# Attention and expert layer on one core: the projection's weights rounded at another step, and the first loads reordered

### What does this kernel compute?

```python
def attention(q, k, v, Wc, bc):
    scores = einsum('bghsd,bgtd->bghst', qh, kh) / sqrt(32)
    out = einsum('bghst,bgtd->bghsd', softmax(scores), vh)
    return out.reshape(b, s, 512) @ Wc.T + bc

x = x + tanh(g_xattn[0]) * attention(layernorm(x), ctx, ctx, Wc, bc)
x = x + tanh(g_ffn[0]) * ffn(layernorm(x))
```

### Which lines change?

The rounding of `wc` and its remainder move from step 1 to step 3 in the loops of ScalarE and VectorE; the tanh of the gates and the scaling of the bias stay in step 1. The load of block 1 of `x` is issued ahead of the gates and the bias, those of blocks 2 and 3 ahead of the projection's weights. The router's weights get a semaphore of their own.

```diff
             load_x(0)
             load_keys(0)
+            load_x(1)
             with nc.allow_non_contiguous_dma(reason="the gates"):
                 sp.dma_start(tanh_g[:, 0:1], g_xattn...).then_inc(loaded, 16)
                 sp.dma_start(tanh_g[:, 1:2], g_ffn...).then_inc(loaded, 16)
                 sp.dma_start(bias_out, bc...).then_inc(loaded, 16)
-            load_x(1)
             load_keys(1)
+            load_x(2)
+            load_x(3)
             sp.dma_start(wc, wc_t.rearrange("(j p) n -> p j n", p=P)).then_inc(wc_loaded, 16)
-            load_x(2)
             sp.dma_start(values, ctx.rearrange("(b p) d -> p b d", p=P)).then_inc(ctx_loaded, 16)
             with nc.allow_non_contiguous_dma(reason="the gates"):
                 sp.wait_ge(gates_zeroed, 1)
-                sp.dma_start(gates[:, :, 0:E], gate_t...).then_inc(loaded, 16)
-                sp.dma_start(gates[:, :, E:E + 1], sgate_t...).then_inc(loaded, 16)
-            load_x(3)
+                sp.dma_start(gates[:, :, 0:E], gate_t...).then_inc(gates_loaded, 16)
+                sp.dma_start(gates[:, :, E:E + 1], sgate_t...).then_inc(gates_loaded, 16)
...
                 if b == QUAD - 1:
-                    pe.wait_ge(loaded, 16 * 5)
+                    pe.wait_ge(gates_loaded, 16 * 2)
...
                 if i == 1:
+                    act.wait_ge(loaded, 16 * 3)
+                    nc.scalar.activation(tanh_g[:, :], tanh_g[:, :], ACT.Tanh).then_inc(gates_tanh, 1)
+                if i == 3:
                     act.wait_ge(wc_loaded, 16)
                     nc.scalar.activation(wc_high[:, :, :], wc, ACT.Copy).then_inc(wc_highs, 1)
-                    act.wait_ge(loaded, 16 * 3)
-                    nc.scalar.activation(tanh_g[:, :], tanh_g[:, :], ACT.Tanh).then_inc(gates_tanh, 1)
...
                 if i == 1:
+                    dve.wait_ge(gates_tanh, 1)
+                    nc.vector.tensor_scalar(bias_out, bias_out, tanh_g[:, 0:1], None, ALU.mult).then_inc(bias_scaled, 1)
+                if i == 3:
                     dve.wait_ge(wc_highs, 1)
                     nc.vector.tensor_tensor(wc_low[:, :, :], wc, wc_high[:, :, :].bitcast(F32),
                                             ALU.subtract).then_inc(wc_lows, 1)
-                    dve.wait_ge(gates_tanh, 1)
-                    nc.vector.tensor_scalar(bias_out, bias_out, tanh_g[:, 0:1], None, ALU.mult).then_inc(bias_scaled, 1)
```

More of the change, by code:

```diff
@@ L176, in flamingo_block @@
         loaded = sem("loaded")
+        gates_loaded = sem("gates_loaded")
         wc_loaded = sem("wc_loaded")
@@ L259, in _ @@
                 sp.wait_ge(gates_zeroed, 1)
-                sp.dma_start(gates[:, :, 0:E], gate_t.rearrange("(c p) e -> p c e", p=P)).then_inc(loaded, 16)
-                sp.dma_start(gates[:, :, E:E + 1], sgate_t.rearrange("(c p) e -> p c e", p=P)).then_inc(loaded, 16)
-            load_x(3)
+                sp.dma_start(gates[:, :, 0:E], gate_t.rearrange("(c p) e -> p c e", p=P)).then_inc(gates_loaded, 16)
+                sp.dma_start(gates[:, :, E:E + 1], sgate_t.rearrange("(c p) e -> p c e", p=P)).then_inc(gates_loaded, 16)
             for i in range(2, B + 5):
```

### What does the profiler show before the change?

One profiled execution on the slowest core, in us unless ns is written; L12 is line 12 of the kernel. 1 busy time (PEld: TensorE's weight loads), 2 busy tenths in 40 slices (PEclk: granted clock), 3 DMA queues, 4 the chain that ended last, 5 costly groups with the idle time before them and its releaser, 6 DMA issues.

```text
span 484.8 us, 8503 instructions
## 1 busy us (share of the span) xinstructions
PE 438.9 (91%) x2622; PEld 313.6 (65%) x2622; DVE 286.7 (59%) x659; ACT 209.6 (43%) x745; POOL 181.8 (38%) x206
## 2 busy tenths in 40 slices
PE   2179899899999897989999999999999999999997
PEld 2156566666656654443777777777777578888885
DVE  2558998998998835971333333333333677856513
ACT  1487998899799804000222222222222532212111
POOL 2267577667757500020233323332230077740000
PEclk9999999999999998999999999999999999999999
DMA  6616352233220107928345555455453258760202
GB/s 190 180 45 203 110 190 67 80 91 96 72 82 22 46 23 281 434 72 361 114 155 166 173 161 163 159 172 174 152 159 125 87 153 274 240 201 1 87 0 87
DMA packets 27529, 68.46 MB, mean 141 GB/s; under 512 B 5280, under 2 KB 5280, under 8 KB 27232
## 3 DMA queue, kind: packets, MB, share of 16 engines
q1 hardware_dynamic: 21168, 47.23, 27.5%
q0 software_dynamic: 6320, 20.71, 15.5%
HBM read 47.22 MB, written 20.71 MB: 140 GB/s over the span
## 4 chain that ended last, share of the span: by engine, by line
PE 72%; DVE 12%; ACT 8%; issue 4%; DMA 1%; SPq 1%; DVEq 0%; POOL 0%; ACTq 0%; POOLq 0%
PE bank L607 19%; PE bank L578 18%; PE bank L383 8%; PE bank L594 8%; ACT experts L666 6%; PE bank L424 5%; PE bank L492 3%; PE bank L441 3%; PE bank L476 2%; PE bank L429 2%; DVE experts L801 2%; PE bank L483 1%; DMA ws_down<-wc_t 1%; DVE experts L814 1%; DVE oT_parts L819 1%
## 5 line engine op out<-in xcount | busy, mean ns | idle before, releaser
L362 POOL DMA_INDIRECT gathered<-xn_dram,slot_token x47 | 44.6, 950 | 140.1 <-PE bank L383 106.2
L578 PE MATMUL bank<-experts,shared 128*128 x376 | 92.4, 389 | 1.0 <-ACT shared L727 1.0
L666 ACT ACTIVATE experts<-bank,experts 128x128 f32<-128x128 f32 x256 | 91.6, 418 | 3.5 <-DVE experts L801 3.5
L383 PE MATMUL bank<-ident,experts 128*128 128x128 f32 x384 | 60.3, 289 | 27.7 <-DVE experts L796 18.8
L578 PEld LDWEIGHTS bank<-experts,shared 128*128 128x128 f32 x376 | 67.6, 189 | 25.1 <-issue 17.8
L326 POOL TENSOR_TENSOR experts<-experts 128x512 f32<-128x512 f32 x64 | 66.0, 1040 | 40.7 <-DVE experts L808 40.7
L383 PEld LDWEIGHTS bank<-ident,experts 128*128 128x128 f32 x384 | 44.9, 145 | 49.0 <-DVE experts L796 22.2
L666 ACT ACTIVATION_READ_ACCUMULATOR experts<-bank,experts 128x1 f32 x256 | 66.3, 259 | 0.0
L607 PE MATMUL bank<-x_parts,ws_parts 128*128 128x512 f32 x264 | 61.7, 391 | 0.0
L723 ACT ACTIVATE silu_c<-bank 128x128 f32<-128x128 f32 x47 | 13.0, 277 | 102.2 <-PE bank L578 102.2
L607 PEld LDWEIGHTS bank<-x_parts,ws_parts 128*128 128x128 f32 x264 | 49.6, 188 | 10.7 <-issue 0.5
(11 more groups left out here) (131 smaller groups left out, 618.3 us busy)
## 6 DMA issues: line engine op xcount, KB each, us to landing
y_dram<-shared SPq DMA_DIRECT2D x47, 256.0 KB, 2.8
xs<-x SPq DMA_DIRECT2D x16, 256.0 KB, 3.2
experts<-keys_t SPq DMA_DIRECT2D x64, 64.0 KB, 1.9
xn_dram<-experts SPq DMA_DIRECT2D x16, 256.0 KB, 3.2
experts<-w_t SPq DMA_DIRECT2D x1, 4096.0 KB, 14.1
out<-xs SPq DMA_DIRECT2D x16, 256.0 KB, 2.9
ws_down<-wc_t SPq DMA_DIRECT2D x1, 1024.0 KB, 6.6
ws_gate<-wsg_t SPq DMA_DIRECT2D x1, 1024.0 KB, 5.5
```

What stands on the lines that cost most here:

```text
L362: pool.indirect_dma_start(gathered[:, t % RING, :], None, xn_dram, bass.IndirectOffsetOnAxis(ap=slot_token[:, t:t + 1].bitcast(U32), axis= ...
L383: last = pe.transpose(dst[:, c * P:(c + 1) * P], src[:, c * P:(c + 1) * P], ident[:, :])
L578: mm = pe.matmul(bank[4 + v][:, 0:2 * I], xgT[:, v, c * P:(c + 1) * P], w13[:, bass.ds(expert[t - 1] * DC + c, 1), :], start=(c == 0), sto ...
L666: last = nc.scalar.activation(probs[:, h * P:(h + 1) * P], bank[j][:, g * P:(g + 1) * P], ACT.Exp, bias=neg_max[:, h:h + 1], accum_out=row ...
```

### How long did it take before?

| | |
|---|---|
| time, median of 3 runs | 486.42 us (486.03 to 487.05) |
| the profiled execution, its own time | 486.36 us |
| span of its profile | 484.8 us |
| TensorE matmul busy | 438.9 us, 91% |
| VectorE busy | 286.7 us, 59% |
| ScalarE busy | 209.6 us, 43% |
| GpSimd busy | 181.8 us, 38% |
| share of TensorE in the chain that ended last | 72% |
| share of VectorE in it | 12% |

### Faster or slower?

The edit saved 0.51% of the run time.

| | before | after |
|---|---|---|
| time, median | 486.74 us (6 runs) | 484.31 us (6 runs) |
| the profiled execution, its own time | 486.36 us | 483.82 us |
| span of its profile | 484.8 us | 482.3 us |

The changed kernel is faster: the ratio is 0.9949, with a 95% interval of 0.993 to 0.9968, about 2.4 us between the medians.

The account below looks back on a forecast made before the run. In the first 40 us the chain of waits between engines filling the attention pipeline was taken as the bound. 7.9 - 4.5 = 3.4 us, less 0.7 us for TensorE's slow pace, left 2.7 us gained: 483.7 us, range 482.2 to 485.7.

Parts of the forecast that it names:

- The start of the third turn: VectorE's loop, i = 2: block 0's scores, no longer the weights' rounding, release it at 10.2 us, 7.9 us gained.
- The rounding given back: Ahead of the first projection: the moved rounding and remainder (1.92 and 2.29 us) end at 38.0 us, 4.5 us given back.
- The clock behind the wait: First projection: TensorE, idle some 5 us, may return to its slow pace; 0.7 us lost on average, up to 2 us.
- the strongest way to the other side: TensorE slow through first projection, transposes and scores, doubling 5 us; with a late bias about 487.5 us; slower given 0.05.
- Everything later only shifted: After attention: everything is shifted, not changed, so no further gain or loss.

### Why the prediction came near, with three of its terms off

The measured 484.31 us lie 0.6 us above the forecast of 483.7 us and inside its range. The main cause is shown: the rounding of the projection's weights no longer stands in front of VectorE's third turn (the pass of its loop that begins with block 0's first maxima), and block 1's work starts 9.0 us earlier (its transposes at 11.65 instead of 20.67 us). With the rounding put back and the loads left in the changed order the kernel took 488.65 us, 4.3 us more. Most of the 9 us is given back at the first projection. The load order is needed too. With the rounding moved and the loads in their old order the kernel took 485.6 us against 486.3 us, and in the profiled executions its scores behind the first projection came only 0.15 us earlier than in the kernel before.

- **The start of the third turn.** The forecast was that block 0's scores would release it at 10.2 us, 7.9 us earlier. The first maxima came at 10.03 us, so the release was right; the gain by then was 8.28 us (from 18.31 us), since the kernel before took up the maxima only 0.2 us after the bias. It grew to 9.0 us, mostly because the normalisation of block 1 took 0.95 instead of 1.48 us, and was 9.1 us when block 0's attention output was ready for the projection. The bias landed in time: tanh began at 8.37 us against a forecast of 8.8 us. The term was 1.2 us too small.
- **The rounding given back.** The forecast was that the first projection would wait 4.5 us longer for the two instructions, and the traces show 4.7 us (9.14 us ahead before it, 4.42 us behind it). ScalarE's and VectorE's parts lay where they were expected, and the rounding is the wait that ended last. But a second one stood close behind it: the remainder is the last instruction in VectorE's turn, and that turn left it free only 0.45 us before ScalarE's part was done. With only one sixteenth of the weights rounded, the first projection still started only 2.0 us earlier, at 27.05 instead of 29.06 us, and half of the price remained.
- **The clock behind the wait.** This term was put at 0.7 us on average and at most 2 us, and it failed by its size: 2.7 us. TensorE was idle for 5.5 us, and its granted clock was then 0.50 (1.2 instead of 2.4 GHz) from 29 to 35 us; the eight matmuls of the first projection took 3.75 us on the chain, those of the second 2.13 us. So what the prediction held for the strongest way to the other side, a TensorE that stays slow through the first projection and its transposes, is what happened; it cost 2.7 us and not the 5 us put there (which, taken from the gain of 3.4 us, would have given 488.0 and not 487.5 us). With 18 small matmuls filling that wait the clock stayed at 1.00 and the kernel took 482.04 us, with the scores behind the projection 2.54 us earlier. The Trainium skill, "TensorE: Matmul & The Clock Gate", Part 1, says that the throttled clock is the default and that activity releases it; the trace agrees, with half the clock for 6 us after the idle 5.5 us.
- **Everything later only shifted.** This step failed, in the kernel's favour. Through the attention it held: 1.72 us ahead at the scores, and the same when the ranking began. But in the profiled executions the ranking's 17 matmuls took 2.2 us before at a granted clock of 0.50, and 1.3 us after at 1.00, behind equal idle times of 2.4 us. That is 0.9 of the 2.5 us between the two spans. It can't be counted as an effect of the change, because the mean clock differs from one execution to another. Of 24 executions of the kernel before, six had a mean granted clock of 1.0 (485.87 to 486.34 us) and 18 had 0.995 or 0.996 (485.62 to 487.94 us). Of six executions of the changed kernel, two had 0.993, the profiled one among them (483.82 and 484.12 us), and four had 0.989 (484.08 to 485.13 us). The same page, same part, says that the gate's timing does not start anew with a kernel and that the effect varies from run to run; these spreads agree with it.

So the sum was 9.1 - 4.7 - 2.7 = 1.7 us that the change accounts for on the attention's path, where 7.9 - 4.5 - 0.7 = 2.7 us was forecast, and 0.8 to 0.9 us more by the clock in the routing. That the time came so near the forecast is in part luck: the clock behind the wait cost 2.0 us more than forecast, an earlier start than forecast gave 1.2 us of it back, and the clock in the routing another 0.8 us.

What stays open is how much of the 2.4 us between the medians is the clock in the routing. With the kernel before kept busy ahead of the ranking alone, the ranking took 1.3 us in its profiled execution, but the median was 486.94 us, not lower, and eight of twelve executions still showed a granted clock of 0.996.

### What carries over to other kernels?

Moving an instruction out of the way of the start pays in full only if its new place has slack. Here the new place lay directly ahead of the first use of the result, and 4.7 of the 9.1 us won came back as a wait. Look there not only at the length of the instruction but also at what stands in front of it in its engine's turn: a remainder of 0.28 us still held the projection for some 2.3 us. Look also at what its consumer does meanwhile. Here TensorE idled 5.5 us, the work behind the wait ran at half the clock, and that took another 2.7 us. Cheap matmuls that ended just before the release won 2.5 us of it back; too many of them (10.1 us instead of the 5.5 us to be filled) cost the whole gain. The order of the loads mattered only for the load that ended a wait. With the weights still waited for, the new order made this kernel 0.4% slower; with the rounding moved, the same order brought the scores 1.57 us earlier.

### What did the runs show of the hardware that was not expected?

- The clock after a short idle stretch is not settled by its length. Behind 2.4 us of idle time the ranking ran at a granted clock of 0.50 in the kernel before and of 1.00 in the changed one. With the ranking at full clock, the routing's next matmuls fell to 0.63 after 2.65 us of idle time in one kernel (2.05 us for 32 matmuls) and stayed at 1.00 in another (1.57 us).
- The clock can fall some time after work has resumed: with hardly any rounding, behind 3.08 us of idle time, the first projection matmuls from 27.05 us on took about 0.40 us each at a granted clock of 1.00, and those from 28.51 us on 0.63 us at 0.50.
- A float32 matmul of the identity, 128 by 128, is recorded twice, and 44 of them took 10.09 us, 0.23 us each, at full clock. A group of four float32 transposes of the same size took 0.60 us, 0.15 us each, in the same trace.
